# Attention 0: a sequence of its own for the first tile, a two-tile first table part, six staging slots, one wait per group of weights

**Profile.** How to read it: one execution, slowest core, us unless ns; L and a number is a source line. 1 busy time by engine, 2 the same in 40 slices (tenths; PEclk the granted TensorE clock), 3 DMA queues, 4 the chain that set the end, 5 groups by cost and what they waited for, 6 DMA issues and landing times. The chain is left out here.

```text
span 2096.1 us, 48009 instructions
## 1 busy us (share of the span) xinstructions
PE 1773.0 (85%) x13414; PEld 1273.5 (61%) x13415; DVE 1376.9 (66%) x2920; ACT 1089.6 (52%) x3153; POOL 1062.8 (51%) x1492
## 2 busy tenths in 40 slices
PE   3199999999999999998888899988177777777399
PEld 1077777777777777776445555555155655555276
DVE  4677777777787777776534444444278888886543
ACT  3477777777777777776542222222044444443133
POOL 3177776777777677773001111111188888886000
PEclk9599999999999999999999999999689999998699
DMA  4200000000000000010521111111321111110011
GB/s 151 69 16 28 28 28 28 23 18 28 28 28 28 27 22 20 28 50 18 183 73 45 50 50 50 50 50 45 58 52 40 40 40 40 40 40 17 13 38 38
DMA packets 107205, 89.83 MB, mean 43 GB/s; under 512 B 50465, under 2 KB 97569, under 8 KB 107169
## 3 DMA queue, kind: packets, MB, share of 16 engines
q1 hardware_dynamic: 100640, 71.54, 11.8%
q0 software_dynamic: 6528, 17.83, 3.2%
HBM read 67.31 MB, written 22.02 MB: 43 GB/s over the span
## 5 line engine op out<-in xcount | busy, mean ns | idle before, releaser
L1303 POOL DMA_INDIRECT e_rows<-y,e_now x72 | 68.3, 949 | 395.6 <-DVE e_now L1437 395.3
L946 ACT ACTIVATE score<-score,nb,rqT 128x128 f32<-128x128 f32 x512 | 224.3, 449 | 1.3 <-DVE nb L774 1.3
L420 POOL TENSOR_TENSOR q<-q 128x512 f32<-128x512 f32 x128 | 159.2, 1277 | 20.7 <-DVE q L752 20.7
L791 DVE TENSOR_TENSOR attnT_lo<-outp,attnT_hi 128x512 f16<-128x512 f32 x128 | 87.8, 686 | 104.9 <-ACT attnT_hi L960 104.9
L1416 ACT ACTIVATE e_iThi<-e_turn_i 128x512 f16<-128x512 f32 x72 | 43.0, 597 | 217.5 <-PE e_turn_i L1361 217.5
L1446 DVE TENSOR_TENSOR e_iTlo<-e_turn_i,e_iThi 128x512 f16<-128x512 f32 x72 | 49.8, 692 | 158.5 <-ACT e_iThi L1416 158.5
L622 PE MATMUL outp<-wo_hi,attnT_hi 128*128 128x256 f16 x512 | 140.6, 275 | 1.4 <-DVE attnT_lo L791 1.4
L622 PE MATMUL outp<-wo_lo,attnT_hi 128*128 128x256 f16 x512 | 140.2, 274 | 0.0
L622 PE MATMUL outp<-wo_hi,attnT_lo 128*128 128x256 f16 x512 | 140.2, 274 | 0.0
L589 PE MATMUL score<-kT,qT 128*128 128x128 f32 x1024 | 135.2, 275 | 0.0
L612 PE MATMUL outp<-PT,v 128*128 128x256 f32 x512 | 131.9, 380 | 3.8 <-DVE attnT_lo L791 3.8
(11 more groups left out here) (323 smaller groups left out, 5824.6 us busy)
## 6 DMA issues: line engine op xcount, KB each, us to landing
sorted<-e_result SPq DMA_DIRECT2D x72, 128.0 KB, 1.7
split_b_stage<-in_e_w SPq DMA_DIRECT2D x16, 512.0 KB, 4.3
a_ctx<-in_ctxT SPq DMA_DIRECT2D x64, 128.0 KB, 2.4
raw<-rope_tables SPq DMA_DIRECT2D x192, 32.0 KB, 2.0
xt<-in_x SPq DMA_DIRECT2D x32, 128.0 KB, 2.2
ctx<-in_ctxT SPq DMA_DIRECT2D x32, 128.0 KB, 2.1
rope_tables<-table SPq DMA_DIRECT2D x4, 1024.0 KB, 4.5
xres<-in_x SPq DMA_DIRECT2D x32, 128.0 KB, 2.1
```

What stands on the lines that cost most here:

```text
L420: pool.tensor_tensor(y, y, z, ALU.add).then_inc(po_add, 1)
L791: dve.tensor_tensor(attnT[1][:, part, w // 2, :], outp[:, :].rearrange("p (h s) -> p h s", h=2 * GROUP), attnT[0][:, part, w // 2, :], ALU ...
L946: i = act.activation(part, part, ACT.Exp, bias=nb[:, w % 2, m:m + 1], scale=rqT[:, w // 2, pair:pair + 1], accum_out=es[:, w % 2, m:m + 1])
L1303: pool.indirect_dma_start(rows[:, k, :], None, y1, bass.IndirectOffsetOnAxis(ap=now[:, k:k + 1], axis=0)).then_inc(rows_in[k], 16)
```

**Timings so far.**

| what | value |
|---|---|
| median of 3 runs | 2099.93 us |
| profiled execution, its own time | 2097.94 us |
| span of its profile | 2096.1 us |
| PE, DVE, ACT, POOL busy | 85%, 66%, 52%, 51% of the span |

**Task.**

```python
q = (draft_hidden @ Wq.T).reshape(bsz, draft_len, H, HD)
q = _rms_norm(q, q_norm_w).transpose(0, 2, 1, 3)
kv_in = jnp.concatenate([context_hidden, draft_hidden], axis=1)
k = (kv_in @ Wk.T).reshape(bsz, total_len, KVH, HD)
v = (kv_in @ Wv.T).reshape(bsz, total_len, KVH, HD).transpose(0, 2, 1, 3)
k = _rms_norm(k, k_norm_w).transpose(0, 2, 1, 3)
full_position_ids = jnp.concatenate([context_position_ids, draft_position_ids], axis=1)
q = _rope(q, draft_position_ids)
k = _rope(k, full_position_ids)
scores = jnp.einsum('bhqd,bhkd->bhqk', q, k) * SCALE
probs = jax.nn.softmax(scores, axis=-1)
attn = jnp.einsum('bhqk,bhkd->bhqd', probs, v)
...
x = x + jnp.tanh(g_xattn[0]) * _L0_xattn_ref(_layernorm(x, axis=-1), ctx_2048, ...)
```

**Patch.** The first table part has two tiles, and parts of eight follow, so that there are five. The weights have six slots. SyncE loads wk, then the first tile's tokens and context, then the constants, wq and wv, and stores the first table part behind them. On each engine the first tile has a written-out sequence in place of `iteration(0, None, None)`: TensorE waits for wk's low half, for wq's, and for wv's, each where it first uses them; VectorE and ScalarE place the pieces and the second table part between the steps of the tile; GpSimd takes the context's low half before the tables. ScalarE makes two pieces of wo between the squares and the turns, and two behind the values. At the end of attention 0, the six pieces of the second layer's weights are loaded at one place. The rest of the order is unchanged.

```diff
--- before.py
+++ after.py
@@ RopeTables
-    TILES = 8
+    FIRST, TILES = 2, 8
...
-        self.parts = [slice(k, min(2 * NT, k + n)) for k in range(0, 2 * NT, n)]
+        edges = [0, *range(2 * self.FIRST, 2 * NT, n), 2 * NT]
+        self.parts = [slice(*part) for part in zip(edges, edges[1:])]
@@ WeightSplit
-    PIECE, SLOTS = 1024, 5
-
-    def __init__(self, nc, stack, tag, jobs):
+    PIECE = 1024
+
+    def __init__(self, nc, stack, tag, jobs, slots):
+        self.SLOTS = slots
@@ attention0
-        split = WeightSplit(nc, ctx, "split_a", weights + later)
-        QKV, ALL, LATER = 6, 10, len(split.pieces)
-        FIRST = split.SLOTS
+        split = WeightSplit(nc, ctx, "split_a", weights + later, 6)
+        K, QK, QKV, ALL = 1, 5, 6, 10
@@ sync
-            split.load(sp, 0, FIRST)
+            split.load(sp, 0, K)
             sp.dma_start(ident[:, :], a["ident"]).then_inc(const_in, 16)
-            for dst, src in ((router[:, :, :], gate_dram.rearrange("p (c e) -> p c e", c=DC)),
...
-                sp.dma_start(dst, src).then_inc(const_in, 16)
...
+            def load_constants():
+
+                for dst, src in ((router[:, :, :], gate_dram.rearrange("p (c e) -> p c e", c=DC)),
...
+                    sp.dma_start(dst, src).then_inc(const_in, 16)
...
                 if first:
+                    load_constants()
+                    split.load(sp, K, QKV)
                     rope.store(sp, 0)
                     sp.wait_ge(rope.stored, 16)
...
             load_res(0)
-            split.load(sp, FIRST, ALL)
+            split.load(sp, QKV, ALL)
+            rope.store(sp, 1)
             for tile, src in constants:
                 sp.dma_start(tile[:, :], src).then_inc(const_done, 16)
             load(1)
-            for k in range(1, len(rope.parts)):
+            for k in range(2, len(rope.parts)):
                 rope.store(sp, k)
...
-            split.load(sp, ALL, ALL + FIRST)
+            split.load(sp, ALL)
...
-                if c == NT - 1:
-                    split.load(sp, ALL + FIRST)
@@ gpsimd
-            iteration(0, None, None)
+            root_x(0)
+            low_context(0)
+            tables(0)
+            add(0, "k0")
...
@@ tensor
+            x_turn(0)
+            pe.wait_ge(split.low_made, K)
+            project(0, "k0")
+            project(0, "k1")
+            pe.wait_ge(split.low_made, QK)
+            project(0, "q2")
...
             pe.wait_ge(split.low_made, QKV)
-            iteration(0, None, None)
+            project(0, "v1")
...
@@ vector
-            split.low_scaled(dve, 0, QKV)
-            iteration(0, None, None)
+            split.low_scaled(dve, 0, K)
+            statistics(0)
+            standard_x(0)
+            split.low_scaled(dve, K, 2)
+            low_x(0)
+            split.low_scaled(dve, 2, 3)
+            rope.reduce(dve, 1)
+            split.low_scaled(dve, 3, QKV)
+            rotate(0, "k0")
...
             split.low_scaled(dve, QKV, ALL)
-            for k in range(1, len(rope.parts)):
+            for k in range(2, len(rope.parts)):
                 rope.reduce(dve, k)
@@ scalar
-            split.high_only(act, 0, 2)
+            split.high_only(act, 0, K)
             rope.sines(act, 0)
+            high_context(0)
+            split.high_only(act, K, 2)
+            high_x(0)
             split.high_only(act, 2, QKV)
-            iteration(0, None, None)
-            split.high_only(act, QKV, ALL)
-            for k in range(1, len(rope.parts)):
+            rope.sines(act, 1)
+            squares(0, "k0")
...
+            squares(0, "q1")
+            split.high_only(act, QKV, ALL - 2)
+            turned(0, "tk0")
...
+            turned(0, "tk1")
+            values(0, 0)
+            values(0, 1)
+            split.high_only(act, ALL - 2, ALL)
+            moved_rq(0)
+            for k in range(2, len(rope.parts)):
                 rope.sines(act, k)
```

More of the change, by code:

```diff
@@ L310, in _ @@
             rope.load(sp, a["pos"], a["freq"])
-            split.load(sp, 0, FIRST)
+            split.load(sp, 0, K)
             sp.dma_start(ident[:, :], a["ident"]).then_inc(const_in, 16)
-            for dst, src in ((router[:, :, :], gate_dram.rearrange("p (c e) -> p c e", c=DC)),
[L314 to L319, removed]
-                sp.dma_start(dst, src).then_inc(const_in, 16)
-            for s in (x_in, ctx_in, raw_in, xres_in, y1_out):
-                sp.sem_inc(s, 16)
+            for n in (x_in, ctx_in, raw_in, xres_in, y1_out):
+                sp.sem_inc(n, 16)
+            def load_constants():
+                for dst, src in ((router[:, :, :], gate_dram.rearrange("p (c e) -> p c e", c=DC)),
+                                 (gate[:, :], g_xattn.partition_broadcast(P)),
+                                 (qw[:, 0, :], qnw.partition_broadcast(P)), (kw[:, 0, :], knw.partition_broadcast(P)),
+                                 (qw[:, 1, 0:HALF], qnw[HALF:].partition_broadcast(P)),
+                                 (qw[:, 1, HALF:], qnw[0:HALF].partition_broadcast(P)),
+                                 (kw[:, 1, 0:HALF], knw[HALF:].partition_broadcast(P)),
+                                 (kw[:, 1, HALF:], knw[0:HALF].partition_broadcast(P))):
+                    sp.dma_start(dst, src).then_inc(const_in, 16)
             def load(t, first=False):
@@ L479, in iteration @@
                     root_q(t, 0)
-            iteration(0, None, None)
+            root_x(0)
+            low_context(0)
+            tables(0)
+            add(0, "k0")
+            root_k(0, 0)
+            scale_k(0, 0)
+            add(0, "k1")
+            root_k(0, 1)
+            add(0, "q0")
+            add(0, "q3")
+            add(0, "q2")
+            add(0, "q1")
+            scale_k(0, 1)
+            root_q(0, 1)
+            root_q(0, 0)
             iteration(1, 0, None)
@@ L696, in iteration @@
                     move_rq(t)
-            pe.wait_ge(split.low_made, QKV)
-            iteration(0, None, None)
+            x_turn(0)
[4 more added lines that the diff above has]
+            project(0, "q2")
+            project(0, "q0")
+            project(0, "q3")
+            project(0, "q1")
+            turn(0, "tk0")
+            pe.wait_ge(split.low_made, QKV)
+            project(0, "v1")
+            turn(0, "tq3")
+            turn(0, "tq0")
+            turn(0, "tq2")
+            turn(0, "tq1")
+            scores(0, 1)
+            turn(0, "tk1")
+            scores(0, 0)
+            project(0, "v0")
+            move_rq(0)
             pe.wait_ge(split.low_made, ALL)
@@ L869, in _ @@
             rope.reduce(dve, 0)
-            split.low_scaled(dve, 0, QKV)
-            iteration(0, None, None)
+            split.low_scaled(dve, 0, K)
[7 more added lines that the diff above has]
+            rotate(0, "k0")
+            rotate(0, "k1")
+            rotate(0, "q2")
+            rotate(0, "q0")
+            rotate(0, "q3")
+            rotate(0, "q1")
+            sum_squares(0, 1)
+            sum_squares(0, 0)
             split.low_scaled(dve, QKV, ALL)
-            for k in range(1, len(rope.parts)):
+            for k in range(2, len(rope.parts)):
                 rope.reduce(dve, k)
@@ L1017, in iteration @@
                     values(t, 1)
-            split.high_only(act, 0, 2)
+            split.high_only(act, 0, K)
             rope.sines(act, 0)
+            high_context(0)
+            split.high_only(act, K, 2)
+            high_x(0)
             split.high_only(act, 2, QKV)
-            iteration(0, None, None)
-            split.high_only(act, QKV, ALL)
-            for k in range(1, len(rope.parts)):
+            rope.sines(act, 1)
+            squares(0, "k0")
+            squares(0, "k1")
+            squares(0, "q2")
+            squares(0, "q0")
+            squares(0, "q3")
+            squares(0, "q1")
+            split.high_only(act, QKV, ALL - 2)
+            turned(0, "tk0")
+            turned(0, "tq3")
+            turned(0, "tq0")
+            turned(0, "tq2")
+            turned(0, "tq1")
+            turned(0, "tk1")
[4 more added lines that the diff above has]
+            for k in range(2, len(rope.parts)):
                 rope.sines(act, k)
@@ L1102, in route0 @@
             "dv_step", "dv_hot", "dv_diff", "ac_exp", "pe_count", "dv_dest", "dv_pick", "pe_pick", "ac_const", "pe_rest"))
-        split = WeightSplit(nc, ctx, "split_b", weights)
+        split = WeightSplit(nc, ctx, "split_b", weights, 5)
         block = ctx.enter_context(nc.Block())
```

**Outcome.** The edit hardly moved the run time (-0.33%).

With the change the kernel takes 2090.85 us (median of 6 runs, 2087.86 to 2094.81) against 2097.69 us for the kernel before (6 runs, 2094.83 to 2100.37): 6.84 us less, a ratio of 0.9967 with a 95% interval of 0.9953 to 0.9982. The profiled execution has a span of 2089.1 us against 2096.1, 7.0 us less. In the two series of experiments further down the kernel before took 2092.47 and 2091.56 us, so each of their times is set against the kernel before in its own series.

What follows compares the result with a forecast made beforehand. The opening of attention 0, about 95 us, was taken as bound by engines waiting for one another and for transfers. Gains 10.5 + 1 + 2.6 = 14 us, less one for the constants, gave 2087 us, range 2083 to 2091.5.

Steps and rivals of the forecast that it cites:

- six slots are what lets wv be loaded early: Opening of attention 0: six staging slots let wv be issued with wq, where five issued its load only at 23.91.
- The first rotation at about 27, a gain of 10.5 us: First tile: tables at about 26, low halves and second table part in idle time, so the rotation gains 10.5 us.
- the one for the constants: Ahead of wq: the constants may hold the first normalization and the weights; one us taken off the sum.
- The tables at about 26, because the store is a quarter as large: First tile: with a store a quarter as large, its tables were expected at about 26.
- 7.2 us of table work filling idle time: VectorE before the rotations: the second table part, moved ahead, costs 7.2 us and fills time that was idle.
- About 1 us net from placing two pieces of wo earlier: Behind the first tile: two pieces between squares and turns delay turns some 2 us but shorten the tail; net about 1.
- 2.6 us from a shorter last part: Behind the first tile: three table parts still follow, but the last has 12 entries instead of 16, about 2.6 us less.
- a shift in the opening passes straight to the end: Whole span: everything after the opening starts when the second tile starts, so a shift there reaches the end.
- the kernel gets slower if the store queues behind the weights until past 40: Small store behind 2.5 MB of weights, tables after 40: about 2106 us; chance of slower 0.02.

**Why the prediction was right in direction and twice too large in size.**

The main cause of the measured outcome is the early load of wv. Before, SyncE issued it only after the store of the first table part, at 23.91 us, and the whole first tile stood behind its low half; with six staging slots as the only edit to the kernel before, it was issued at 4.08, the first rotation moved from 37.52 to 30.86, and the kernel took 6.30 us less (ratio 0.9970), beside 6.84 us (0.9967) for the whole change. The prediction named this cause. It forecast 2087 us, 12.9 us under the 2099.93 it started from; the median came at 2090.85, 6.84 us under the kernel before, inside the stated range of 2083 to 2091.5 but near its end. Each gain in its sum came out smaller than it was priced and the cost that it took off larger, so no error made up for another.

- That six slots are what lets wv be loaded early: half right. In the old order they do it alone. In the new order they are not needed: the changed kernel with five slots, in one run, had the first rotation at 30.86 and the second tile at 86.80, as with six (31.42 and 86.63).
- The first rotation at about 27, a gain of 10.5 us: this is the step that failed. It came at 31.42, a gain of 6.1. The term that was mis-sized is the one for the constants, eight small transfers put ahead of wq: the prediction took one microsecond off for them. They let the normalization start at 15.06 and wq's first high half at 14.28. With the constants loaded behind the weights those came at 8.97 and 9.95, the first rotation at 26.55, and the time was 11.16 us under the kernel before and not 6.84. That is 4.9 us at the rotation for the term priced at 1 (the rows of the tables landed earlier too, by 22.45 and not 25.26, so this is the price at both chains together).
- The tables at about 26, because the store is a quarter as large: wrong too, they ended at 31.34. The store took 8.5 us to land behind 2.5 MB of weights (the 1 MB store of before took 4.5 us), and GpSimd's six table steps took 6.1 us and not 2.6, since VectorE made low halves meanwhile. No run shows either chain alone holding the rotation of the changed kernel. Kept apart from VectorE's low halves, the tables ended at 27.72 and the rotation still came at 31.16, because the low halves then came after them; with the store ahead of the weights the tables ended at 30.78 and the rotation came at 31.79, straight behind VectorE's last low half. In the changed kernel the two chains, VectorE's low halves and GpSimd's tables, end within 0.8 us of each other, and both begin with transfers that the new order makes late.
- 7.2 us of table work filling idle time: it did fill it (VectorE was busy for 10.98 us of 20 to 32, before 2.18), but nothing came of it behind the first tile, because the two-tile part makes five parts of four. Three parts still followed, as the prediction counted; it did not ask what four would give. With a first part of eight tiles the rotation stayed at 31.46, two parts followed, and the second tile started at 78.13 in place of 86.63; that kernel took 18.98 us less than the one before.
- About 1 us net from placing two pieces of wo earlier: not there. From the first rotation to the end of wo's low halves it takes 24.55 us before, 24.68 after, and 24.93 with six slots alone and the old placing. The two pieces left behind the tile still waited 6.49 us for ScalarE's high halves, where all four had waited 8.11.
- 2.6 us from a shorter last part: 2.11 measured, from 32.64 to 30.53 us.
- That a shift in the opening passes straight to the end: nearly. Of 8.08 us at the second tile 7.0 reach the end of the span. 0.41 us go in the second tile, and 7.66 are left at the start of the last tile; the 0.7 us behind it lie within the spread of the six runs (2087.86 to 2094.81).
- That the kernel gets slower if the store queues behind the weights until past 40: the store did queue, but its rows were there at 25.26, far from 40.

**What to carry to other kernels.**

Ask first which single wait releases the stage, and try the smallest edit that removes it: here one staging slot gave 6.30 us, and a rewritten opening 6.84. Where every transfer goes through one queue, price a transfer by what is issued ahead of it and not by its size alone, and count small constants too. When work is moved into idle time, count what is left behind: a part cut smaller to start sooner can add a part to the end, and here that cost 8.5 us and gained nothing.

**What the runs showed of the hardware that was not expected.**

VectorE and GpSimd slow each other where VectorE makes low halves. A table step of GpSimd took 1.43 us beside them and 0.45 without, the scaling of k 2.02 us (44.15 on) and 1.03, and VectorE's own low half 1.48 and 1.22 us; an edit that only keeps them apart brought GpSimd back. Low halves are not the only work that does it: in that kernel the table step at 24.84, beside VectorE's last angle step, still took 0.81 us. Beside the rotations, where one of VectorE's two inputs comes from PSUM (the memory that the matmuls write), GpSimd's k addition kept its 1.26 us. The Trainium skill, SBUF — State Buffer, section "Who interferes with whom", says that a VectorE instruction with two inputs in SBUF contends with a GpSimd instruction that reads SBUF; the traces agree with it for the low halves, whose two inputs are in SBUF (the on-chip working memory).

A transfer's place in the queue set its landing: the same 256 KB store took 8.5 us behind wq and wv and 2.5 us ahead of them, and then the rows read after it came late. The Trainium skill, DMA: Bandwidth & Descriptors, section "Queues, rings and completion order", says that each DMA engine takes the descriptors of a ring in order; the two landings agree with that.

Starting the k projections early left TensorE idle for 7.00 us in the middle of the first tile:

```profile
29.27 0.61 PE L526 MATMUL proj<-wq_hi,kv_hi 128*128 128x512 f16 x1 [7.00 <-DVE wq_lo L169]
```

Its granted clock was 1.00 (2.4 GHz) from 17 to 22 us and 0.50 (1.2 GHz) from 29 to 32; from 32 to 52 it was 0.75 on average, where it was 1.00 before. Its matmuls for the third and fourth projection took 0.63 us each, which were 0.38 before. The first nine matmuls of the projections took about as long (0.58 to 0.63 us) in both kernels, at a granted clock of 1.00, so the granted clock alone doesn't tell here which matmuls are slow. VectorE waited 1.80 us for the fourth projection, which also began late, at 34.15, after 2.14 us in which TensorE waited for ScalarE. From the first rotation to the end of the last one it took 10.25 us and not 9.56; how much of that is the clock was not tried.
